# Reordering the start of a 16-head attention: first maxima, first head pair, and folds dealt over the first units

## The diff under test

The folds `lk:0 lq:0 lk:1` are issued first, then eight filler matmuls into bank 0, whose results are not used, then only head pair 0. Scores and maxima of units 0 and 1 follow at once; `k:1`, `q:1`, `lv:0`, `lq:1` and the value jobs come behind them, dealt over units 0 to 4, with VectorE's part of them placed by a table of its own (`DVE_AT`). The lo parts of pair 0 are made per half, each behind its own hi part or semaphore. The doubled query weight is written by two VectorE operations instead of one and a ScalarE copy. Banks of the first jobs are numbered anew. Three small operations on constants move to unit 3.

```diff
-
-
-FIRST_JOBS = "lk:0 lq:0 lk:1 lq:1 x:0 k:0 q:0 k:1 q:1"
-NEXT_JOBS = "lv:0"
-FIRST_BANKS = (2, 3, 4, 5, 1, 0, 7, 6, 2, 3)
-
-FOLD_LATER = "lk:1 lq:1"
-JOBS_AT = {0: "v:0 lv:1 v:4 k:2", 1: "v:2", 2: "v:6", 3: "q:2 q:3", 5: "k:3", 7: "lo:0", 8: "lo:1", 9: "k:4",
+FILL_FIRST = 8
+
+
+
+FOLD_JOBS, FIRST_JOBS = "lk:0 lq:0 lk:1", "x:0 k:0 q:0"
+NEXT_JOBS = "k:1"
+FIRST_BANKS = (2, 3, 4, 1, 6, 7, 5, 6, 7, 4, 5, 7)
+
+DVE_AT = {0: "lv:0 k:1", 1: "q:1", 2: "lq:1"}
+JOBS_AT = {0: "q:1 lv:0", 1: "v:0 lq:1", 2: "lv:1 v:4", 3: "v:2 k:2", 4: "v:6 q:2", 5: "q:3 k:3", 7: "lo:0", 8: "lo:1", 9: "k:4",
            11: "q:4", 12: "v:1", 13: "v:3 v:7", 14: "k:5", 15: "q:5", 17: "k:6 q:6", 20: "v:5 iv:0", 22: "k:7",
            23: "q:7", 24: "iw:0"}
...
-JOBS = jobs_in(FIRST_JOBS) + jobs_in(NEXT_JOBS) + [f for w in range(UNITS0) for f in jobs_at(w)]
+JOBS = jobs_in(FOLD_JOBS) + jobs_in(FIRST_JOBS) + jobs_in(NEXT_JOBS) + [f for w in range(UNITS0) for f in jobs_at(w)]
 JOB = {f: m for m, f in enumerate(JOBS)}
...
-DVE_FIRST = [f for f in jobs_in(FIRST_JOBS) if f[0] not in BY_ACT and f not in jobs_in(FOLD_LATER)]
-DVE_JOBS = DVE_FIRST + jobs_in(NEXT_JOBS) + jobs_in(FOLD_LATER) + [f for w in range(UNITS0) for f in jobs_at(w) if f[0] not in BY_ACT]
+
+def dve_at(w):
+    placed = [f for text in DVE_AT.values() for f in jobs_in(text)]
+    return jobs_in(DVE_AT.get(w, "")) + [f for f in jobs_at(w - 1) if f[0] not in BY_ACT and f not in placed]
+
+
+DVE_JOBS = jobs_in("lk:0 lq:0 k:0 q:0 lk:1") + [f for w in range(UNITS0) for f in dve_at(w)]
 ACT_JOBS = [f for f in JOBS if f[0] in BY_ACT]
...
             def queries0(bank, n):
 
                 if n < 4:
-                    pe.wait_ge(*released(("lq", 0)))
+                    pe.wait_ge(*((Z["wq_twice"], 1) if n < ONCE else released(("lq", 0))))
                     pe.wait_ge(*released(("x", 0)))
-                    pe.wait_ge(Z["wq_doubled"], 1)
                 if n < ONCE:
                     for s in range(2):
...
-                if h // 2 < ONCE:
+                if h == 0:
+                    pe.wait_ge(Z["first_lo"], 1)
+                elif h // 2 < ONCE:
                     pe.wait_ge(*released(("q", h // 2)))
                 else:
                     pe.wait_ge(Z["q_doubled"], doubled(h // 2))
...
+            for f in jobs_in(FOLD_JOBS):
+                job(f)
+            for _ in range(FILL_FIRST):
+                mm(ps[:, 0, 0:128], down[:, 0, :], up[0][:, 0:128], start=True, stop=True)
             for f in jobs_in(FIRST_JOBS):
                 job(f)
             for w in range(LEAD0):
@@ -1147,6 +1159,8 @@
                     for s in range(2):
...
                         rows = slice(64 * s, 64 * s + 64)
                         last = a.copy(k_st[rows, 2 * n + s, :], bank[rows, :])
+                        if n == 0 and s == 0:
+                            last.then_inc(Z["first_hi"], 1)
                     last.then_inc(Z["hi_done"], 1)
...
 
-                    act.wait_ge(*released(("lq", 0)))
-                    twice = wq_twice.rearrange("p (h o d) -> p h o d", o=2, d=DH0)
-                    a.copy(twice[:, :, 1, :], twice[:, :, 0, :]).then_inc(Z["wq_doubled"], 1)
...
-            act.wait_ge(Z["in_csr"], 16)
-            a.activation(tanh_g[:], cst[:, C_GX:C_GX + 4], ACT.Tanh).then_inc(Z["gates_tanh"], 1)
+            for f in jobs_in(NEXT_JOBS):
+                job_part(f)
...
+                if w == 3:
+                    act.wait_ge(Z["in_csr"], 16)
+                    a.activation(tanh_g[:], cst[:, C_GX:C_GX + 4], ACT.Tanh).then_inc(Z["gates_tanh"], 1)
...
                     full, c0 = ps[:, job_bank(JOB[f]), :], 128 * ONCE
-                    v.scalar_tensor_tensor(twice[:, :, 0, :], heads(full[:, 0:c0]), down_all[:, L_ALPHA:L_ALPHA + 1],
-                                           heads(w[:, 0:c0]), ALU.mult, ALU.add)
+                    for o in range(2):
+                        ins = v.scalar_tensor_tensor(twice[:, :, o, :], heads(full[:, 0:c0]), down_all[:, L_ALPHA:L_ALPHA + 1],
+                                                     heads(w[:, 0:c0]), ALU.mult, ALU.add)
+                    ins.then_inc(Z["wq_twice"], 1)
                     return v.scalar_tensor_tensor(w[:, c0:512], full[:, c0:512], down_all[:, L_ALPHA:L_ALPHA + 1], w[:, c0:512],
                                                   ALU.mult, ALU.add)
...
-                dve.wait_ge(Z["hi_done"], with_hi(f))
+                if f == ("k", 0):
+                    dve.wait_ge(Z["first_hi"], 1)
+                else:
+                    dve.wait_ge(Z["hi_done"], with_hi(f))
                 if kind == "k":
 
                     for s in range(2):
+                        if f == ("k", 0) and s == 1:
+                            dve.wait_ge(Z["hi_done"], with_hi(f))
                         rows, other = slice(64 * s, 64 * s + 64), slice(64 * (1 - s), 64 * (1 - s) + 64)
                         ins = v.tensor_tensor(k_st[other, 2 * n + s, :], bank[rows, :], k_st[rows, 2 * n + s, :].bitcast(F32),
...
+                    return ins
+                if n == 0:
+                    for s in range(2):
+                        ins = v.scalar_tensor_tensor(q_lo[:, s, :], bank[:, N * s:N * s + N], SCALE0, q_hi[:, s, :].bitcast(F32),
+                                                     ALU.mult, ALU.subtract)
+                        if s == 0:
+                            ins.then_inc(Z["first_lo"], 1)
                     return ins
...
-            for f in DVE_FIRST:
+            for f in jobs_in("lk:0 lq:0 k:0 q:0"):
                 job_part(f)
             for w in range(LEAD0):
                 row_max(w)
-            for f in jobs_in(NEXT_JOBS) + jobs_in(FOLD_LATER):
-                job_part(f)
-            dve.wait_ge(Z["in_csr"], 16)
-            v.tensor_scalar(cst[:, C_XQ:C_XK], cst[:, C_XQ:C_XK], SCALE1, None, ALU.mult)
-            ew_k = cst[:, C_EW:C_EW + 3 * NODES].rearrange("p (c n) -> p c n", n=3)[:, :, 1]
-            v.tensor_scalar(ew_k, ew_k, SCALE1, None, ALU.mult)
+            job_part(("lk", 1))
             for w in range(UNITS0):
                 if w % 2 == 0:
                     copy0_even(w)
                 if w + LEAD0 < UNITS0:
                     row_max(w + LEAD0)
-                for f in jobs_at(w - 1):
+                for f in dve_at(w):
                     job_part(f)
+                if w == 3:
+                    dve.wait_ge(Z["in_csr"], 16)
+                    v.tensor_scalar(cst[:, C_XQ:C_XK], cst[:, C_XQ:C_XK], SCALE1, None, ALU.mult)
+                    ew_k = cst[:, C_EW:C_EW + 3 * NODES].rearrange("p (c n) -> p c n", n=3)[:, :, 1]
+                    v.tensor_scalar(ew_k, ew_k, SCALE1, None, ALU.mult)
```

More of the change, by code:

```diff
@@ L335, in build @@
             "ipa_shifted ipa_exp ipa_probs ipa_T ipa_ready "
-            "wq_doubled q_doubled job_full hi_done job_act job_dve a_score a_max a_exp a_turned a_even a_odd a_inv_ready a_wide_done a_inv_full "
+            "wq_twice first_hi first_lo q_doubled job_full hi_done job_act job_dve a_score a_max a_exp a_turned a_even a_odd a_inv_ready a_wide_done a_inv_full "
             "pv_pair pair_out y_full logits_full w1_hi w1_lo x_hi x_lo gap_ready gap_exp h_full tanh_done hs_ready w2_done expert_done "
```

## The computation

```python
def _L0_xattn_ref(x, context, Wq, Wk, Wv, Wo, bo, q_down, q_up, q_alpha, k_down, k_up, k_alpha, ...):
    HEADS, DIM_HEAD, RANK, IPA_TOKENS = 16, 64, 32, 4
    q_in = x @ Wq + _lora(x, q_down, q_up, q_alpha)      # x is the layer-normed row
    ...
    k_in = org_ctx @ Wk + _lora(org_ctx, k_down, k_up, k_alpha)
    v_in = org_ctx @ Wv + _lora(org_ctx, v_down, v_up, v_alpha)
    out = _attention(q_in, k_in, v_in)
    ipa_k = ipa_ctx @ Wk_ipa
    ipa_v = ipa_ctx @ Wv_ipa
    out_ipa = _attention(q_in, ipa_k, ipa_v)
    out = out + IPA_SCALE * out_ipa
    return out @ Wo + bo + _lora(out, o_down, o_up, o_alpha)
```

## Baseline

| | |
|---|---|
| time, median of 3 | 274.79 us (274.2 to 275.81) |
| profiled execution's own time | 277.8 us |
| span of its slowest core (core 0) | 275.9 us |
| spans of the 8 cores | 267.5 to 275.9 us |
| mean granted TensorE clock, core 0; core 6 | 0.959; 0.995 |
| busy share of the span: TensorE, VectorE, ScalarE, GpSimd | 88%, 73%, 65%, 39% |
| chain that ended last: TensorE, VectorE, ScalarE | 66%, 14%, 8% |

### One profiled run, no edit

How to read it: one execution, slowest core, us unless ns; L and a number is a source line. 1 busy time by engine, 2 the same in 40 slices (tenths; PEclk the granted TensorE clock), 3 DMA queues, 4 the chain that set the end, 5 groups by cost and what they waited for, 6 DMA issues and landing times.

```text
span 275.9 us, 5891 instructions; the slowest of 8 cores (267.5 to 275.9 us)
## 1 busy us (share of the span) xinstructions
PE 244.2 (88%) x2015; PEld 188.5 (68%) x2015; DVE 201.1 (73%) x492; ACT 178.5 (65%) x507; POOL 107.3 (39%) x184
## 2 busy tenths in 40 slices
PE   3596999999999998799998989589898989898983
PEld 1253656565757576699976767487787879797862
DVE  3449678858668656895765786667788888878874
ACT  2052686776555525468947855667788988788870
POOL 4189740472202176998010000284044361707001
PEclk9977999999979999999997999959999999999998
DMA  6993000000016099700000000000000000000000
GB/s 132 230 308 88 1 4 0 2 0 1 2 29 276 4 295 295 296 0 2 0 4 0 2 0 4 0 0 2 0 2 5 0 2 0 4 4 0 2 1 21
DMA packets 2669, 13.92 MB, mean 50 GB/s; under 512 B 464, under 2 KB 816, under 8 KB 2224
## 3 DMA queue, kind: packets, MB, share of 16 engines
q1 hardware_dynamic: 2640, 13.54, 16.5%
HBM read 13.41 MB, written 0.13 MB: 49 GB/s over the span
## 4 chain that ended last, share of the span: by engine, by line
PE 66%; DVE 14%; ACT 8%; issue 6%; DMA 3%; POOL 2%; SPq 0%; POOLq 0%; DVEq 0%
PE ps L939 11%; PE ps L953 9%; PE ps L738 6%; PE ps L978 6%; PE ps L721 5%; PE ps L710 5%; PE ps L845 4%; DMA cst<-in_cst 3%; PE ps L826 3%; DVE r_nm L1668 2%; ACT pq L1293 2%; DVE k_st L1435 1%; PE ps L912 1%; PE ps L749 1%; PE ps L614 1%
## 5 line engine op out<-in xcount | busy, mean ns | idle before, releaser
L1293 ACT ACTIVATE pq<-ps,r_nm 128x256 f32<-128x256 f32 (+1 forms) x112 | 56.0, 511 | 6.3 <-DVE r_nm L1668 4.6
L1668 DVE TENSOR_REDUCE r_nm<-ps 128x2 f32<-128x512 f32 (+1 forms) x64 | 43.8, 686 | 11.0 <-PE ps L939 10.8
L939 PE MATMUL ps<-kpad,parts 128*128 128x256 f32 (+1 forms) x224 | 48.3, 337 | 3.0 <-ACT kpad L1351 1.1
L953 PE MATMUL ps<-cst,pq 128*128 128x128 f32 x256 | 40.2, 280 | 5.8 <-DVE w L1674 4.9
L1181 ACT ACTIVATE pq<-ps,nm 128x508 f32<-128x508 f32 x32 | 21.9, 685 | 28.3 <-DVE nm L1496 28.2
L953 PEld LDWEIGHTS ps<-cst,pq 128*128 128x128 f32 x256 | 29.7, 143 | 11.8 <-ACT pq L1293 5.7
L939 PEld LDWEIGHTS ps<-kpad,parts 128*128 128x128 f32 x224 | 33.0, 202 | 6.2 <-issue 5.8
L548 POOL TENSOR_SCALAR kpad<-k_hi 32x256 fp32r<-32x256 f32 x40 | 16.0, 400 | 36.9 <-ACT k_hi L1320 34.0
L1299 ACT COPY w<-ps 128x512 f32<-128x512 f32 x32 | 18.9, 589 | 12.1 <-PE ps L953 11.5
L1674 DVE COPY w<-ps 128x512 f32<-128x512 f32 x32 | 21.9, 685 | 2.5 <-PE ps L953 2.5
L721 PE MATMUL ps<-cst,pq 128*128 128x128 f32 x128 | 20.6, 284 | 3.1 <-ACT pq L1181 3.1
(11 more groups left out here) (248 smaller groups left out, 527.5 us busy)
## 6 DMA issues: line engine op xcount, KB each, us to landing
raw<-in_raw SPq DMA_DIRECT2D x1, 3840.0 KB, 20.3
w<-in_w1T SPq DMA_DIRECT2D x1, 2048.0 KB, 7.8
w<-in_w2T SPq DMA_DIRECT2D x1, 2048.0 KB, 9.8
probs<-in_up SPq DMA_DIRECT2D x2, 512.0 KB, 11.9
w_kvc<-in_kc SPq DMA_DIRECT2D x1, 576.0 KB, 9.4
w_qo<-in_w_qo SPq DMA_DIRECT2D x1, 512.0 KB, 14.5
cst<-in_cst SPq DMA_DIRECT2D x1, 449.0 KB, 7.7
w_kvc<-in_w_kv SPq DMA_DIRECT2D x1, 384.0 KB, 12.5
```

Source lines behind the costliest of these rows:

```text
L939: last = mm(ps[:, score_bank(i, u), nk * n:nk * n + nk], qs[:, g, 128 * t:128 * t + 128], all_keys(r, part, 4 * g + j), start=(part == 0), ...
L953: last = pe.transpose(ps[:, 2 + u % 2, 128 * n:128 * n + 128], pq[:, at % 4, 128 * n:128 * n + 128], ident)
L1293: last = a.activation(pq[:, place % 4, nk * n:nk * n + nk], ps[:, score_bank(i, u), nk * n:nk * n + nk], ACT.Exp, bias=r_nm[:, t, h:h + 1] ...
L1668: v.tensor_reduce(r_nm[:, t, 4 * g + at[0]:4 * g + at[-1] + 1], ps[:, score_bank(i, u), :].rearrange("p (n k) -> p n k", n=len(at)), AX.X, ...
```

## Measured

Run time went up by 2.5%.

The changed kernel takes 282.64 us (median of 4 runs, 280.37 to 285.67), against 275.22 us of the kernel before, run beside it (274.20 to 275.81). The ratio is 1.0246, with a 95% interval of 1.0172 to 1.0320: it is slower by about 2.5%. One run, 285.67 us, in which the slowest core was granted a mean clock of 0.946 (0.957 to 0.969 on the slowest cores of the other three), is left out of the ratio, so the ratio is not the quotient of the medians.

The account below looks back on a forecast made before the run. TensorE was taken as the bound until about 60 us; its lost time was to fall from 6.9 to 6.0 us, so 274.79 - 0.9 = 273.9 us, range 271.3 to 276.3 us.

Parts of the forecast that it names:

- The earlier start: Units 0's first maximum at about 17.7 instead of 21.53 us, first turn at about 19.2 instead of 23.07, nearly 4 us earlier.
- the gain: TensorE's lost time was to fall from 6.9 to 6.0 us, a gain of 0.9 us on 274.79 us.
- The wait that was named: New TensorE wait of about 2 us before the first values product, for pair 2's lo part after unit 6's maximum.
- The other idle terms that it named: TensorE idle 1.9 us before the first scores and 1.2 us for lo parts in units 0 to 2.
- The clock behind it: Granted clock of TensorE after the change: about 0.9 us still lost, against 3.4 us before.
- The sum: TensorE's lost time after: 1.9, 1.2 and about 2 us of waits plus about 0.9 us of clock, 6.0 us.
- the way to the slower side: Wait before the first values product grows to 3 us, clock falls behind it: 1.7 us more, ending at about 276.5 us.
- TensorE's work does not go away: Key pair 1, query pair 1 and three folds fall between the turns; TensorE is again the bound until about 60 us.

## Looking back

### Why the prediction was wrong

The prediction was 273.9 us, with 271.3 to 276.3 us as its range and a chance of 0.19 for slower; the kernel took 282.64 us.

- **The earlier start: right in direction, too large in size.** It said that VectorE's first row maximum would start at about 17.7 instead of 21.53 us and the first turn (TensorE's transposes of unit 0) at about 19.2 instead of 23.07 us, with only head pair 0 ahead of them. On the slowest core of each execution they start at 18.08 and 20.56; over the eight cores the median first maximum moves from 19.1 to 17.2 us. The reading took the slowest core alone, whose lost clock before (0.56 for 3.80 us, 0.62 for 4.50 us) the other cores shared only in part; that execution took 277.8 us, 3.0 us more than the median of 274.79 us that the gain was taken from. And the keys of pair 1, which the prediction put between the turns, stand ahead of the first turn in TensorE's list, from 18.62 us.
- **The wait that was named: right, and nearly its size.** It reckoned about 2 us before the first values product (TensorE's first product of the turned exponentials with the values), since key pair 2 now sat in the PSUM bank that this product takes over, and VectorE makes that pair's lo part, what the hi part leaves over, only behind the maximum of unit 6. The wait measured 2.39 to 2.40 us on every core. The other idle terms that it named came out no larger than reckoned: 1.7 us for 1.9 before the first scores, and 0.32 us of idling from 20.5 to 32.1 us, where it had 1.2 us for lo parts.
- **The clock behind it: the step that failed first.** The sum kept 0.9 us for lost clock in the whole start, and told of a fall behind this wait only as the way to the slower side, if the wait grew to 3 us. The wait did not grow, and the clock fell there on all eight cores, to 0.50, for about 3.6 us on the core that reached it first and at least 6.4 us on the slowest. On that core 3.60 us at 0.53 behind the wait before the first scores and 6.40 us at 0.50 behind this one make 3.60 x 0.47 + 6.40 x 0.50 = 4.9 us instead of 0.9. The trace of the kernel before had hinted at it: its cores waited 2.23 to 2.82 us for the first turn, and on six of the eight the clock was down at the latest 1.5 us behind that wait's end. With ten matmuls whose results are not used put into the same wait, it stayed at 1.00 on all eight cores, and the stretch from unit 6 to unit 10 took 15.53 us on cores that lost no clock elsewhere, instead of 17.40 to 18.60, which is 1.9 to 3.1 us. The whole kernel took 281.28 us with them, too near to 282.64 us for the time alone to show it. The Trainium skill's page "Perfetto Trace Analysis" (Matmul Optimizations) says that TensorE scales its power with its utilization, so that matmuls should execute back to back in batches; this pair of runs agrees, as far as the granted clock shows it, with 0.50 behind 2.4 us of idling and 1.00 behind the filler.
- **A wait that the sum did not have.** Query pair 3 was moved from unit 3 to unit 5. GpSimd copies it into the other half of the partitions (the doubling), and its list has that doubling ahead of the widening, which spreads the first inverses of the exponentials' sums for TensorE. The inverses were ready at 34.63 us; GpSimd stood idle for 11.07 us until VectorE had made pair 3's lo part, doubled until 48.36, began the widening at 48.45, and TensorE idled for 2.04 us; all cores show 2.03 to 2.04 us. The prediction followed VectorE's and TensorE's lists and not GpSimd's. With the doubling put behind the widening, that wait is gone on every core. The Trainium skill's page "TensorE: Matmul & The Clock Gate" (Architectural detail: the array is 16× 32×32, not 1× 128×128) says that each of GpSimd's cores takes its work strictly first in, first out; the trace agrees, with a 0.40 us operation held for 13.8 us after its input was ready.
- **"TensorE's work does not go away": right.** Value job 6, query pair 2 and query pair 3 now stand behind unit 6 and take 2.9 us there, nearly the whole lead of 3.2 us.

The main cause of the measured outcome is thus the new order's two waits of TensorE, with the clock that falls behind them: the changed kernel with key pair 2 and value job 2 in each other's banks took 277.87 us instead of 282.64, with GpSimd's widening ahead of the doubling 279.79 us, and with both 274.54 us, against 275.48 us of the kernel before beside it. The 279.79 us is not clear of noise by its time alone, but with the banks exchanged the same change of GpSimd's order brings 277.87 down to 274.54 us, and those intervals lie apart (1.0057 to 1.0129 and 0.9956 to 0.9994 of the kernel before). That the moved work alone is what slowed the kernel is ruled out by the run with both edits, in which all of it is still in its new place. Why the clock falls behind such a wait on most cores and not on all stays open: with the widening ahead and the same 2.40 us wait left, it fell on six of eight. What the early start is worth by itself, as against the filler matmuls at the start or the split lo parts of the first pair, was not taken apart; together, once the waits are gone, the change brings 0.25% (0.06% to 0.44%).

### What to carry to other kernels

When jobs are dealt anew over units, follow every engine's list to the first consumer, and ask of each bank or buffer who takes it over next and what that one must wait for: here two bank numbers cost more than 4 us. A short wait of TensorE must be priced with the clock behind it, since the work that follows can run at half the speed for longer than the wait lasted (here at least 6.4 us behind 2.4 us). And a lead gained at the start is only worth what the bounding engine no longer has to do later; put off, its work comes back, here 2.9 of 3.2 us.

### What the runs showed of the hardware that had not been expected

An idle stretch of 2.40 us was followed by a granted clock of 0.50 (1.2 GHz) on all eight cores of the changed kernel; with only GpSimd's widening put first, the same stretch was followed by it on six cores, and the other two kept 1.00 for the 6 us behind it. Stretches of 1.7 to 2.0 us, before the first scores and before the first inverses, were followed by it only on some cores of the changed kernel's execution (on three of eight at the former, on four of eight at the latter). How long the clock then stayed low differed by core, from about 3.6 us on core 4 to at least 6.4 us on core 7, with the same instructions behind the wait.
